# A gathered tile fetched row by row by SyncE in every fourth edge body, and the radial features loaded by ScalarE

## The diff under test

SyncE fetches the rows of one tile over four bodies instead of six, in 14 places of 9 or 10 rows instead of 22 places of up to 6, and reads 16 addresses at a time into registers instead of 8. GpSimd leaves out one gather in every fourth body. The loads of the radial features are issued by ScalarE, behind its first products of a half body; SyncE keeps the loads of indices and factors.

```diff
-FETCH_EVERY = 6
+FETCH_EVERY = 4
 NF = (NB - 1) // FETCH_EVERY
-FETCH_ROWS = 6
-FETCH_REGS = 8
+FETCH_PLACES = 4 * FETCH_EVERY - 2
+FETCH_REGS = 16
...
             def fetch_rows(l, t, place):
-                rows = range(FETCH_ROWS * place, min(P, FETCH_ROWS * place + FETCH_ROWS))
-                if rows:
-                    sp.sem_inc(s_rowgo, 1)
+                if place >= FETCH_PLACES:
+                    return
+                rows = range(P * place // FETCH_PLACES, P * (place + 1) // FETCH_PLACES)
+                sp.sem_inc(s_rowgo, 1)
                 for p in rows:
                     if p % FETCH_REGS == 0:
                         sp.load(at_regs, row_at[0:1, ds(t * P + p, FETCH_REGS)])
...
                     sp.wait_ge(s_n2, 4 * B + 2 * half - 2)
+                    sp.sem_inc(s_rowgo, 1)
                 sp.dma_start(sh[...], sh_t[...]).then_inc(s_sh[half], 16)
-            def load_es(l, b, half, first):
-                B = NB * l + b
-                if not first:
-                    sp.wait_ge(s_h, 4 * B + 2 * half - 2)
-                sp.dma_start(es[64 * half:64 * half + 64, :], es_t[l][...]).then_inc(s_es[half], 16)
...
                         for half in range(2):
-                            load_es(l, b, half, False)
                             load_idx(l, b, (t, i + 1), half, False)
                             fetch_rows(l, t, 4 * i + 2 * half)
                             load_sh(l, b, half, False)
...
         def _(act):
+            def load_es(l, b, half):
+                act.dma_start(es[64 * half:64 * half + 64, :], es_t[l][...]).then_inc(s_es[half], 16)
...
                     ins.then_inc(s_esh, 1)
+                    if k == 0:
+                        if not last:
+                            load_es(l, b + 1, half)
+                        elif l == 0:
+                            load_es(1, 0, half)
                     act.wait_ge(s_p1, T + 1)
```

More of the change, by code:

```diff
@@ L343, in load_sh @@
                     sp.wait_ge(s_n2, 4 * B + 2 * half - 2)
+                    sp.sem_inc(s_rowgo, 1)
                 sp.dma_start(sh[:, half, :, :].rearrange("p k c -> p (k c)"),
                              sh_t[:, ds((b * 2 + half) * 2 * U * 4, 2 * U * 4)]).then_inc(s_sh[half], 16)
-            def load_es(l, b, half, first):
-                B = NB * l + b
-                if not first:
-                    sp.wait_ge(s_h, 4 * B + 2 * half - 2)
-                sp.dma_start(es[64 * half:64 * half + 64, :], es_t[l][ds((b * 2 + half) * 64, 64), :]).then_inc(s_es[half], 16)
             def first_loads(l):
                 for half in range(2):
-                    load_es(l, 0, half, l == 0)
                     load_idx(l, 0, (0, 0), half, l == 0)
@@ L484, in _ @@
         def _(act):
+            def load_es(l, b, half):
+                act.dma_start(es[64 * half:64 * half + 64, :], es_t[l][ds((b * 2 + half) * 64, 64), :])\
+                    .then_inc(s_es[half], 16)
             def gate(l, T, k):
@@ L596, in _ @@
             act.activation(sig[0:CH, 0, 0:1], zero_col[:, :], ACT.Sigmoid)
+            load_es(0, 0, 0)
+            load_es(0, 0, 1)
             act.wait_ge(s_attr, 16)
```

## The computation

```python
f0 = x0 @ Wl1_0 * a * inv8                      # node table, 160 columns with f1
h  = silu(edge_scalars @ (Wfc1 / sqrt(FC_IN)))  # radial features (es in the kernel)
w  = h @ (Wfc2 / sqrt(FC_H))                    # 192 weights per edge
e0, e1 = f0[edge_src], f1[edge_src]             # the gather
mid0 = w0 * e0 * sh0                            # sh: four factors per edge
mid1 = w3 * einsum('eum,em->eu', e1, sh1) / sqrt(3)
mid2 = w1[:, :, None] * e0[:, :, None] * sh1[:, None, :]
mid3 = w2[:, :, None] * e1 * sh0[:, :, None]
n0 = segment_sum(mid0, edge_dst, n) / cnt       # likewise n1, n2, n3
...
x = layernorm(x + layer(x))                     # twice, with other weights
```

## The kernel as it stood

| what | value |
|---|---|
| time, median of 3 runs | 2087.77 us |
| the profiled execution: time, span | 2084.55 us, 2082.7 us |
| busy: PE, DVE, ACT, POOL | 91%, 80%, 71%, 72% |
| granted clock of PE, mean | 0.976 of full speed |
| e_row issues on SyncE | 2048, 0.228 us each (median) |
| SyncE's waits from 200 to 900 us: for `sh`, for `idx`, for the copied tile | 52.5, 34.9, 9.5 us |

### Its profile

The page is one execution under the profiler, slowest core; times in us unless marked ns, Lnnn a source line. Parts: engine busy times, 40 slices in busy tenths (PEclk is TensorE's granted clock), DMA queues, the critical chain, the costliest instruction groups (busy, mean ns, idle before and its releaser), DMA issues.

```text
span 2082.7 us, 64955 instructions
## 1 busy us (share of the span) xinstructions
PE 1889.9 (91%) x17365; PEld 1600.3 (77%) x17366; DVE 1670.3 (80%) x4483; ACT 1484.2 (71%) x5244; POOL 1491.1 (72%) x1573
## 2 busy tenths in 40 slices
PE   8999898999988898999999899999999898989987
PEld 6887777777877777777878787777777777877777
DVE  6888888888888788887658888888888788888876
ACT  4777777777777777777567777777777777777775
POOL 4777777777777777777257777777777777777771
PEclk8999999999999999999989999999999999999999
DMA  6333333333333333333023333333333333333331
GB/s 187 76 76 77 76 76 76 76 76 77 75 76 77 74 77 77 76 75 77 25 73 76 77 76 75 77 75 76 77 77 75 77 77 74 78 75 78 76 74 40
DMA packets 168312, 159.70 MB, mean 77 GB/s; under 512 B 87700, under 2 KB 142089, under 8 KB 168172
## 3 DMA queue, kind: packets, MB, share of 16 engines
q0 software_dynamic: 74304, 126.91, 25.3%
q1 hardware_dynamic: 90332, 28.99, 5.8%
q10 hardware_dynamic: 3536, 2.52, 0.4%
HBM read 150.86 MB, written 6.10 MB: 75 GB/s over the span
## 4 chain that ended last, share of the span: by engine, by line
POOL 21%; issue 20%; PE 18%; DMA 14%; DVE 9%; ACT 9%; SPq 6%; DVEq 3%; POOLq 1%; ACTq 0%
POOL e_src L457 21%; DMA e_src<-ftab,idx 10%; PE PS L1039 10%; ACT msg L512 4%; ACT e_sh L505 3%; PE PS L1031 3%; SPq L319 3%; DMA idx<-src_t 3%; PE PS L1024 2%; DVE t L793 2%; DVE p L824 1%; SPq L317 1%; DVEq L724 1%; DVE hot L715 1%; PE PS L1096 1%
## 5 line engine op out<-in xcount | busy, mean ns | idle before, releaser
L457 POOL DMA_INDIRECT e_src<-ftab,idx x1548 | 1463.4, 945 | 503.9 <-issue 430.7
L1039 PEld LDWEIGHTS PS<-hot,msg 128*97 128x97 f32 x12512 | 1132.9, 170 | 260.3 <-issue 162.8
L1039 PE MATMUL PS<-hot,msg 128*97 128x97 f32 x12512 | 1193.3, 255 | 118.7 <-ACT msg L512 54.6
L512 ACT ACTIVATE msg<-p,sh 128x64 f32<-128x64 f32 x3128 | 788.9, 335 | 369.5 <-DVE p L824 357.2
L505 ACT ACTIVATE e_sh<-e_src,sh 128x160 f32<-128x160 f32 x1564 | 538.0, 417 | 4.4 <-DMA e_src<-ftab,idx 0.8
L1031 PE MATMUL PS<-w_sb,hT 64*128 64x192 f32 x3128 | 367.0, 351 | 52.5 <-DVE hT L773 47.2
L785 DVE TENSOR_TENSOR em<-e_src,PS 128x384 f32<-128x384 f32 x392 | 216.1, 551 | 228.1 <-DMA e_src<-ftab,idx 225.7
L1031 PEld LDWEIGHTS PS<-w_sb,hT 64*128 64x128 f32 x3128 | 251.1, 188 | 98.1 <-issue 63.7
L1024 PE MATMUL PS<-es,w_sb 32*128 32x256 f32 x784 | 275.5, 431 | 1.1 <-issue 0.6
L489 ACT ACTIVATE sig<-PS 128x256 f32<-128x256 f32 x392 | 146.6, 374 | 155.8 <-PE PS L1024 154.1
L773 DVE SCALAR_TENSOR_TENSOR hT<-PS,sig 128x256 f32<-128x256 f32 x392 | 163.1, 416 | 99.0 <-issue 90.9
(11 more groups left out here) (110 smaller groups left out, 414.3 us busy)
## 6 DMA issues: line engine op xcount, KB each, us to landing
e_row<-ftab SPq DMA_DIRECT2D x2048, 0.6 KB
e_src<-ftab,idx POOLq DMA_INDIRECT x1548
es<-es_t SPq DMA_DIRECT2D x196, 64.0 KB
idx<-src_t SPq DMA_DIRECT2D x196, 4.0 KB
sh<-sh_t SPq DMA_DIRECT2D x196, 16.0 KB
ftab<-FT ACTq DMA_DIRECT2D x6, 320.0 KB, 4.4
XY<-x_nodes SPq DMA_DIRECT2D x6, 320.0 KB, 7.2
ftab<-FT SPq DMA_DIRECT2D x6, 320.0 KB, 2.4
```

The costliest lines, as they stand in the source:

```text
L457: pool.indirect_dma_start(out=e_src[:, q, u, :], out_offset=None, in_=ftab, in_offset=bass.IndirectOffsetOnAxis(ap=idx[:, half, k:k + 1], ...
L512: ins = act.activation(msg[:, k, u, 1 + m, 0:S0], p1[:, k, u, :], ACT.Copy, scale=sh[:, half, k * U + u, 1 + m:2 + m])
L1039: ins = pe.matmul(s_ps(k)[:, c, 0:width], msg[:, k, u, c, :], onehot[:, u, :], start=(u == 0), stop=(u == n - 1))
```

## Timing with the edit

Run time went up by 5.5%.

| | before | after |
|---|---|---|
| time, median of 4 runs | 2087.27 us | 2200.84 us |
| ratio to before | 1 | 1.0546 (95% interval 1.053 to 1.0562) |
| profiled span | 2082.7 us | 2197.8 us |
| from one tile copy of SyncE to the next, mean of the two layers | 118.75 us (six bodies) | 84.2 us (four bodies) |
| the same, per body | 19.79 us | 21.05 us |

What follows compares the result with a forecast made beforehand. GpSimd's gathers paced the kernel before; SyncE, at 82.5 us per four bodies against 78.8 us, would pace it after. 24 x 82.5 - 16 x 118.8 = +80 us gave 2165 us, range 2076 to 2225 us.

Steps and rivals of the forecast that it cites:

- GpSimd's gathers paced the kernel, and eight fewer are worth 10 us: Edge loop: 1548 gathers set the pace; fetch bodies rise from 8 to 12 per layer, saving 8 x 1.25 = 10 us.
- ScalarE takes the loads of the radial features for nothing: ScalarE's two added issues per body fall into its waits and were counted as nothing.
- SyncE becomes the slower engine, and GpSimd waits for it: SyncE's four-body period, 82.5 us, exceeds GpSimd's 78.8 us; index loads come late and gathers wait, +80 us; slower 0.73.
- Its old period: SyncE's work over six bodies before the change, summed the same way: about 104 us against GpSimd's 118.8 us.
- A period of SyncE takes 82.5 us; the kernel takes 2165 us: Four bodies: 128 x 0.42 + 8 x 0.86 + 8 x 2.07 + 5.3 = 82.5 us; forecast 2165 us.
- The mis-sized term: Register loads on SyncE: 8 x 0.86 us per four-body period; a load of 16 costing more was only a risk.
- Each radial load frees 0.53 us: SyncE's half body of 2.6 us loses the moved radial load's 0.53 us, leaving 2.07 us.
- The case against, 2078 us: Moved and halved loads free more of SyncE, which stays under 78.8 us; GpSimd still paces, 2078 us; chance of faster 0.20.

## Afterwards

### Why the prediction was right, and one term of it too small

The main cause of the measured slowdown is SyncE's issue time. With the 128 rows of a fetched tile to issue in four bodies, a period of SyncE (from one copy of a fetched tile to the next) takes 84.2 us, in which it waits for nothing but the landing of that copy (1.4 us), while the gathers of four bodies, 63 at 1.25 us, need 78.8 us; with the rows issued in pairs, two neighbouring rows of the table to an issue, as many packets and half the issues, the kernel took 2077.6 us and not 2200.8 us.

- *GpSimd's gathers paced the kernel, and eight fewer are worth 10 us.* Right: in the kernel with paired rows, where SyncE has room, they came to 9 us by the ratio (0.9956, interval 5 to 13 us) and to 12.8 us by the medians (2090.3 to 2077.6 us), and a period of four bodies took 78.7 us there.
- *ScalarE takes the loads of the radial features for nothing.* Right: that move alone gave 2088.2 against 2090.3 us, ratio 0.9995 (0.9983 to 1.0007).
- *SyncE becomes the slower engine, and GpSimd waits for it.* Right. SyncE's waits for messages and gathers (87.4 us in 700 us before) vanished, its queue holds 55% of the chain that ended last, and GpSimd's idle time ahead of the gathers rose by 127.5 us. Its old period was priced well too, at 104 of 118.8 us: SyncE waited 88.0 of 700 us for other engines, which leaves 612 of 700, or 103.8 of each 118.8 us. It was told too narrowly, though: only the indices were expected late, but VectorE also waited 64.9 us in 700 us for the factors.
- *A period of SyncE takes 82.5 us; the kernel takes 2165 us.* Too small: 84.2 us, and 1.7 us x 24 periods are 41 us, about what the forecast was short (2200.8 - 2165 = 36 us). The mis-sized term is the register load. Eight loads of 16 addresses were priced like loads of 8, at 0.86 us each; that one of 16 may cost more was named as a risk and left out of the sum. The instruction takes 1.14 us with 16 addresses and 0.69 us with 8, and nine row issues take 4.88 - 3.59 = 1.29 us longer with one among them: 8 x (1.29 - 0.86) = 3.4 us too little. The Trainium skill, in "DMA: Bandwidth & Descriptors", section "Latency and other measured facts", gives a floor of about 600 ns for such a load. The traces agree for 8 addresses (0.69 us), and show that a load of 16 lies well above the floor (1.14 us).
- *Each radial load frees 0.53 us.* This error went the other way and by luck hid nearly half of the last one: it was priced by the recorded issue alone. With the radial loads put back on SyncE, the period rose from 84.2 to 90.0 us, 0.72 us for each of eight, so the move freed 1.5 us per period more than was counted. With both terms put right the sum is 82.5 + 3.4 - 1.5 = 84.4 us, against 84.2 us measured.
- *The case against, 2078 us, was that moved and halved loads free so much of SyncE that its period stays under 78.8 us.* The kernel with paired rows gave that time, but only by leaving out 64 issues of 0.42 us in each period; the savings of the change itself left SyncE 5.4 us above the gathers.

The change of the register load was right in itself: with 8 addresses a load the changed kernel took 2286.1 us. In that run a period of the second layer took 1.4 us more than one of the first (88.75 against 87.31 us), right behind the turn of SyncE's loop and without a wait on record; the cause stays open.

### What to carry to other kernels

An engine that only issues DMAs is not counted as busy, so price it by itself: take a stretch in which it waited for nothing, split it into rows, register loads, other loads and the turn of the loop, and hold the sum for the new period against the period of the engine that paces. Once that sum crosses the pace, each microsecond of issue counts in every period (here 24 times), whereas below it the same instructions are free: moving the loads of the radial features off SyncE changed nothing while GpSimd set the pace (2088.2 against 2090.3 us), and putting them back on it where SyncE set the pace cost 132 us. And price an instruction by start to start, at the size that it will have: the recorded 0.53 us of a load was 0.72 us, and a register load of twice the addresses took 1.14 us and not 0.69 us.

### What the runs showed of the hardware

- A load of 16 addresses into SyncE's registers took 1142 ns in the changed kernel (median of 192) and one of 8 took 692 ns in the kernel before (median of 256): by these two sizes some 56 ns for each further address and 240 ns besides, an estimate from two points.
- A row's issue took 228 ns by its record, in both kernels, but 0.42 us from start to start, 3.59 us for nine. Between two rows lie the register operations of each (44 and 29 ns).
- A DMA of two rows from SyncE took hardly longer to issue than one of a single row: 237 against 228 ns (medians).
- The issue of one 64 KB load of the radial features took 0.53 us by its record (median) and 0.72 us of SyncE's period.
